# A two-layer graph network on one core: the order of one-hot transposes, score transposes and scans within a slot of the first layer

**Profile.** How to read it: one execution, slowest core, us unless ns; L and a number is a source line. 1 busy time by engine, 2 the same in 40 slices (tenths; PEclk the granted TensorE clock), 3 DMA queues, 4 the chain that set the end, 5 groups by cost and what they waited for, 6 DMA issues and landing times. The chain is left out here.

```text
span 1292.3 us, 22240 instructions
## 1 busy us (share of the span) xinstructions
PE 1147.3 (89%) x5219; PEld 880.2 (68%) x5219; DVE 1062.0 (82%) x2575; ACT 886.0 (69%) x2613; POOL 827.1 (64%) x864
## 2 busy tenths in 40 slices
PE   5897999999999999999998776999999999998985
PEld 4665677777777777777774454778778777777763
DVE  5675699999999999999997897678778767776786
ACT  2232698999899989988994485567667767565620
POOL 4005677777777777777760203777777777777775
PEclk9898999999999999999999887999999999999998
DMA  7125677777777777777763013333333333334353
GB/s 205 51 101 172 190 206 215 212 215 210 214 213 215 210 213 214 211 214 213 212 191 123 0 49 94 111 109 107 111 105 109 106 109 107 108 106 113 107 167 118
DMA packets 78767, 195.69 MB, mean 151 GB/s; under 512 B 15691, under 2 KB 34547, under 8 KB 78645
## 3 DMA queue, kind: packets, MB, share of 16 engines
q0 software_dynamic: 54000, 169.58, 47.1%
q1 hardware_dynamic: 21134, 21.50, 5.4%
q10 hardware_dynamic: 3510, 3.20, 0.7%
HBM read 180.98 MB, written 13.24 MB: 150 GB/s over the span
## 5 line engine op out<-in xcount | busy, mean ns | idle before, releaser
L734 POOL DMA_INDIRECT ring<-qv_tab,v_src x440 | 429.2, 975 | 216.3 <-issue 86.6
L1468 POOL DMA_INDIRECT y_ring<-y_tab,e_idx x381 | 373.0, 979 | 191.2 <-issue 78.0
L795 ACT ACTIVATE ring<-ring 128x65 f32<-128x65 f32 x1720 | 431.7, 336 | 0.0
L1567 PE MATMUL bank<-y_ring,hot 128*128 x880 | 243.8, 397 | 48.7 <-SPq L1491 30.5
L1617 DVE SCALAR_TENSOR_TENSOR kx<-bank,rdeg,kx 128x256 f32 x440 | 212.6, 483 | 83.1 <-PE bank L1567 75.6
L854 PE MATMUL bank<-kx,hotT 128*128 x880 | 235.4, 392 | 39.1 <-ACT hotT L752 37.8
L1548 PE MATMUL bank<-y_parts,src_hot 128*128 128x512 f32 x875 | 267.6, 436 | 0.0
L868 PE MATMUL bank<-ring,hot 128*128 128x265 f32 x880 | 259.9, 394 | 2.9 <-DVE acc L1050 2.4
L1502 ACT ACTIVATE src_hot<-src_off,piece_id 128x640 fp32r<-128x640 f32 x175 | 144.8, 828 | 135.8 <-DVE src_off L1584 87.5
L1567 PEld LDWEIGHTS bank<-y_ring,hot 128*128 128x128 f32 x880 | 163.3, 194 | 101.8 <-issue 73.3
L854 PEld LDWEIGHTS bank<-kx,hotT 128*128 128x128 f32 x880 | 160.8, 191 | 94.6 <-issue 73.6
(11 more groups left out here) (269 smaller groups left out, 967.6 us busy)
## 6 DMA issues: line engine op xcount, KB each, us to landing
ring<-qv_tab,v_src POOLq DMA_INDIRECT x440, 3.8
qv_tab<-qv_out SPq DMA_DIRECT2D x25, 264.0 KB, 2.0
y_ring<-y_tab,e_idx POOLq DMA_INDIRECT x381, 2.8
y_tab<-acc SPq DMA_DIRECT2D x12, 256.0 KB, 2.6
out_dram<-kx ACTq DMA_DIRECT2D x24, 128.0 KB
xs<-in_x_dram SPq DMA_DIRECT2D x4, 640.0 KB, 13.3
kx<-in_x_dram SPq DMA_DIRECT2D x4, 640.0 KB
src_i<-in_src_dram SPq DMA_DIRECT2D x35, 64.0 KB, 3.0
```

The source lines that it names most:

```text
L734: pool.indirect_dma_start(one_step(r, 0, PITCH), None, qv_tab, bass.IndirectOffsetOnAxis(ap=v_src[:, r:r + 1], axis=0)).then_inc(got[r % R ...
L795: A.activation(part, part, ACT.Copy, scale=one_step(r, EX + h, EX + h + 1)).then_inc(scaled, 1)
L1468: pool.indirect_dma_start(y_ring[:, e % RH, :], None, y_tab, bass.IndirectOffsetOnAxis(ap=e_idx[:, e:e + 1], axis=0)).then_inc(y_got[e % R ...
L1567: T_.matmul(bank[r % SB][:, 0:D], hot[:, r % HR, :], y_ring[:, bass.ds(places[r % LOADED], 1), :], start=True, stop=True).then_inc(sums_do ...
```

**Starting point.**

| | before |
|---|---|
| median of 3 runs | 1294.98 us |
| lowest and highest | 1290.94, 1295.92 us |
| the profiled execution's own time | 1294.26 us |
| its span in the trace | 1292.3 us |
| TensorE / VectorE / ScalarE / GpSimd busy | 89 / 82 / 69 / 64% of the span |
| gathers of the first layer, first to last start | 105.8 to 671.7 us |

**Task.**

```python
h = relu(layernorm(x))
q, k, v = (h @ W.T + b).reshape(n, 4, 64)        # for each of Wq, Wk, Wv
e   = einsum('ehd,ehd->eh', q[src], k[dst]) / 8
m   = segment_max(e, dst)
ex  = exp(e - m[dst])
agg = segment_sum(ex / segment_sum(ex, dst)[dst] * v[src], dst)
# ... gate with a skip product, layernorm, PReLU; x = x + that
# second layer: segment_sum(h[src] * edge_weight, dst) / degree, [.., h] @ W1.T + b1
```

**Modification.** In the first layer alone the order of instructions within a slot is changed; the set of operations stays. The one-hots are built three groups ahead instead of two, at the end of VectorE's slot, and transposed and copied two groups ahead instead of one, behind the first key product of the slot. Both halves of the key product, the score transpose at a chunk's end, the carrying back of the maxima, the row scan and the steps on the maxima change places, and the third sum of a slot is added ahead of the scans.

```diff
--- before.py
+++ after.py
@@ -796,29 +796,26 @@
 
                 act.wait_ge(tables_set, 1)
                 copy_hot(0)
+                copy_hot(1)
                 for g in range(GR + LAG - 1):
                     v = g - (LAG - 1)
                     if v >= 0:
                         if v % PER == 0:
                             exponentials(v // PER)
                         scale_v(v, 0)
-                        if v % PER > 0:
-                            scale_v(v, 1)
-                    if g + 1 < GR:
-                        copy_hot(g + 1)
-                    if v >= 0:
-                        if v % PER == 0:
-                            scale_v(v, 1)
-                            if v > 0:
-                                fade_of(v // PER)
+                        scale_v(v, 1)
+                        if v % PER == 0 and v > 0:
+                            fade_of(v // PER)
                         if v < SHARED:
                             scale_v(v, 2)
-                        if v < SHARED:
-                            scale_v(v, 3)
                     if g < len(KEYS_IN_SLOT):
                         for T in range(keys_by[g], keys_by[g + 1]):
                             act.wait_ge(keys_done, T - KEYS_AHEAD + 1)
                             A.copy(kx[:, T, :], sum_bank[T % 3][:, 0:D]).then_inc(keys_kept, 1)
+                    if g + 2 < GR:
+                        copy_hot(g + 2)
+                    if 0 <= v < SHARED:
+                        scale_v(v, 3)
                     if g < NG:
                         zero_acc(g)
                     if g % PER == 1 and g < GR:
@@ -909,6 +906,7 @@
                 pe.wait_ge(tables_set, 1)
                 tiles = load_node_tiles(pe, 0)
                 turn_hot(0)
+                turn_hot(1)
                 for m in range(PAIRS):
                     spread_k(0, m, tiles)
                 for g in range(GR + LAG):
@@ -923,12 +921,6 @@
                         turn_rows(g // PER - 1)
                     if v >= 0:
                         sum_v(v, 1)
-                    if g + 1 < GR:
-                        turn_hot(g + 1)
-                    if chunk_begins:
-                        carry_back(g // PER - 1)
-                    if v >= 0:
-                        sum_v(v, 2)
                     if g < len(KEYS_IN_SLOT):
                         for T in range(keys_by[g], keys_by[g + 1]):
                             make_keys(T)
@@ -938,12 +930,18 @@
                         if Q * (g + 2) > KEYS_AHEAD and g < LAG:
                             pe.wait_ge(keys_kept, min(NT, Q * (g + 2)) - KEYS_AHEAD)
                         spread_k(g + 1, 0, tiles)
+                    if g + 2 < GR:
+                        turn_hot(g + 2)
+                    if v >= 0:
+                        sum_v(v, 2)
+                    if chunk_begins:
+                        carry_back(g // PER - 1)
+                    if g + 1 < GR:
+                        spread_k(g + 1, 1, tiles)
                     if chunk_ends:
                         turn_scores(g // PER)
                     if v >= 0:
                         sum_v(v, 3)
-                    if g + 1 < GR:
-                        spread_k(g + 1, 1, tiles)
                     if v + 1 > 0 and (v + 1) % PER == 0 and v + 1 < GR:
                         spread_fade((v + 1) // PER)
                     if g % PER == 2 and g < GR:
@@ -1062,6 +1060,7 @@
                 V.tensor_copy(top[:, 0:1], starts[:, 0:1]).then_inc(tables_set, 1)
                 build(0)
                 build(1)
+                build(2)
                 tiles = coming = load_node_tiles(dve, 0)
                 for g in range(GR + LAG):
                     v = g - LAG
@@ -1084,44 +1083,41 @@
                         mask(g // PER)
                         if v >= 0:
                             add_sum(v, 1, tiles)
-                        if g + 2 < GR:
-                            build(g + 2)
-                        scan_on(g // PER)
                         if v >= 0:
                             add_sum(v, 2, tiles)
+                        scan_on(g // PER)
                         scan_back(g // PER)
                         if v >= 0:
                             add_sum(v, 3, tiles)
+                        if g + 3 < GR:
+                            build(g + 3)
                         continue
                     if g < GR:
                         multiply(g, 0)
+                    if v >= 0:
+                        add_sum(v, 0, tiles)
+                    if g < GR:
+                        multiply(g, 1)
                     if chunk_begins:
                         scan_rows(g // PER - 1)
                         top_of_both(g // PER - 1)
                     if v >= 0:
-                        add_sum(v, 0, tiles)
+                        add_sum(v, 1, tiles)
+                        add_sum(v, 2, tiles)
                     if g < GR:
-                        multiply(g, 1)
-                    if v >= 0:
-                        add_sum(v, 1, tiles)
+                        reduce(g)
                     if chunk_begins:
                         top_of_from(g // PER - 1)
-                    if g + 2 < GR:
-                        build(g + 2)
-                    if chunk_begins:
                         top_of_to(g // PER - 1)
-                    if v >= 0:
-                        add_sum(v, 2, tiles)
-                    if chunk_begins:
                         shift_scores(g // PER - 1)
-                    if g < GR:
-                        reduce(g)
                     if v >= 0 and v % PER == PER - 1 and v + 1 < GR:
                         coming = load_node_tiles(dve, (v + 1) // PER)
                     if chunk_begins and g >= 2 * PER:
                         open_top(g // PER - 1)
                     if v >= 0:
                         add_sum(v, 3, tiles)
+                    if g + 3 < GR:
+                        build(g + 3)
 
         stage.close()
         first_tables.close()
```

**Effect.** Change in run time: +1.9%.

The changed kernel took 1319.47 us (median of 8 runs, 1316.92 to 1322.06) against 1294.55 us for the kernel before (median of 8 as well): the ratio is 1.0192, 95% interval 1.0176 to 1.0208. It is slower by 25 us. The prediction was 1294 us with a range up to 1302.

What follows compares the result with a forecast made beforehand. The prediction took GpSimd's gather queue to bound the first layer's loop: 440 x 1.265 = 557 us against 566 measured, at most about 9 us to win. It expected 1 us of that, so 1294 us, range 1288 to 1302.

Steps and rivals of the forecast that it cites:

- The gathers bound the loop, all three engines stand behind them, so the sum is -1 us: First layer's loop: GpSimd's 440 gathers set the pace, VectorE, ScalarE and TensorE only lose idle time; change -1 us in all.
- 1.265 us a step, never a wait longer than the gap: GpSimd's gathers: 0.960 us busy plus 0.30 us issue gap, 5.06 us a slot; no wait for a sum over 0.3 us.
- Removed waits become other idle time: First layer's loop: removed waits of TensorE (27.5 us in 400), ScalarE (36.7) and perhaps VectorE (10.1) turn into other idle time.
- VectorE has only 0.19 us free in a slot, and adding a sum earlier makes it wait 0.3 us a slot: Strongest way to a loss: slot grows 0.1 us, 11 us over 110 slots, time 1306 us; slower by over 0.5% 0.17.
- Behind the last gather within 1 us: After the last gather (671.71 us) to sums at about 704 us: only one chunk's scans reordered, change within 1 us.

**Why the prediction was wrong.**

**The main cause.** The change puts five pairs of dependent additions side by side on VectorE in each chunk of five slots. An addition right behind an addition starts 0.64 us after it, an unrelated instruction 0.34 us after it. That is 1.5 us a chunk. With four of the five pairs parted on VectorE (in two slots by moving the build ahead of the fourth addition) and TensorE and ScalarE left as changed, the kernel took 1295.33 us instead of 1319.47, which is the time of the kernel before (ratio 1.0004, 0.9995 to 1.0014). With three such pairs put into the kernel before and nothing else it took 1304.32 us instead of 1294.11.

**"The gathers bound the loop, all three engines stand behind them, so the sum is -1 us": the step that failed.** The prediction's sum put at nothing what the new order adds to VectorE's own row of instructions. It added 1.80 us a chunk: 1.52 by the pairs, 0.58 by the steps on the maxima (0.25), neighbouring scans (0.10) and a wait for TensorE's sum (0.23), less 0.30 before the fade. Only 0.75 us, the wait before the row scan, was there to take it up. So the chunk grew from 25.56 to 26.63 us, past anything that the gathers need.

**"1.265 us a step, never a wait longer than the gap": a pace, but no proof of slack.** Twenty gathers at that pace are 25.30 us, and with the pairs parted the chunks came down to 25.39. In the kernel before a chunk was 25.56 us. The 0.26 us between stand in gathers that are recorded longer, one or two of twenty; 15 of the 16 over 1 us among 300 began during one of VectorE's builds of a one-hot and ended 0.83 us after it. No product waited for its rows to land: from the start of the second gather of a product to the product it was never under 5.07 us between 200 and 600 us, and 4.48 us once the additions stood between the products. The gathers also had no slack to lend. They follow the sums through the ring of 36 steps, and the closest came 0.27 us behind the end of its sum, as in the changed kernel, where they wait. The room was about 0.26 us a chunk on the side of a gain and nothing on the side of a loss. The number that tells it was there: 565.9 us from first to last gather against 557, which the prediction named and put down to what might be won.

**"Removed waits become other idle time": half right.** The wait before the row scan did go (1.35 to 0.60 us, -0.75 a chunk), and the build in front of the fade took off 0.30. Both were real gains on VectorE's row, and what the new order adds outweighed them: +1.05 by the intervals, +1.07 measured. Over the 18 chunks of 20 gathers that follow the first 80, which run before or while the sums set in, that makes 19 us, and the last gather is later by just that (671.7 to 690.8).

**"VectorE has only 0.19 us free in a slot, and adding a sum earlier makes it wait 0.3 us a slot": right in kind, too small.** This was the prediction's way to the other side, to 1306 us. The wait was 0.30 us for each of five pairs in five slots, and the named waits in the kernel before were 0.9 us a chunk, 0.18 a slot. The slot still grew by 0.21 us instead of 0.1: the new order also adds 0.06 us a slot beside the pairs, and of the free time 0.15 could be used. In the changed kernel busy time misleads altogether: VectorE is 94% busy there, against 96% before, though its row is full, as the waits between dependent neighbours count as idle. What has to be counted is the distance from start to start. The Trainium skill, "Perfetto Trace Analysis", section "DVE / Act Engine Instruction", states that the profiled end is the acknowledgement of the writes, while the next instruction may begin its prefetch when the execution ends. This trace agrees: 0.42 us long, 0.34 apart. The spacing of 0.64 us could be read in the kernel before, from the additions behind its last gather (686.16 and 686.79 us).

**"Behind the last gather within 1 us": missed.** From the last gather to the last addition it took 34.7 us instead of 32.2. There the shift of the scores comes 7.7 us after the mask (698.15 to 705.85), in the kernel before 5.7, as the maxima's steps stand behind the third sum, and ScalarE waited 3.83 us for it:

```profile
705.85 0.24 DVE L1016 TENSOR_TENSOR diff<-masked_s,top 128x80 f32<-128x80 f32 x1
706.12 0.64 ACT L777 ACTIVATE ring<-diff 128x16 f32<-128x16 f32 x5 [3.83 <-DVE diff L1016]
```

**What was not the cause.** TensorE's waits for late-built one-hots (24.8 us in 400) don't reach VectorE: in the changed kernel VectorE waited for TensorE 2.1 us in 400, 0.23 us a chunk by the starts. With three pairs parted and the one-hots still built last, 15 of the 25 us came back (1304.15 us). With VectorE's new order alone, where TensorE turns one-hots that are two slots old and waits for none, the kernel took 1341.80 us, more and not less. The same run shows that the new order on TensorE and ScalarE is a gain of 22 us once VectorE's order is the new one. The late maxima cost 11 us in the old order (1306.02 us); with the pairs parted they leave ScalarE waiting 19.0 us in 400 and the time unchanged. How the 1.37 us stall of one gather a chunk comes about in detail was not tried apart; it goes when the pairs go (longest wait 0.3 us).

**What to carry to other kernels.**

Before calling an engine free, add up the distances from start to start that its row would have in the new order, without its waits, and compare the sum with the loop's period: here 24.8 us without the wait before the row scan, and 1.8 us more for the new order, is 26.6 against 25.56. When the supposed bound's own pace is within 1% of the period, the gain is capped and the loss isn't. On VectorE, keep an unrelated instruction between two that depend on each other: a reordering that removes a wait of another engine may cost more by making dependent neighbours. When the order on one engine moves, the partners' order has to be judged with it, as VectorE's half alone cost twice the whole (48 us against 25).

**What the runs showed of the hardware.**

- VectorE, additions of 128x265 float32 from PSUM onto SBUF: an instruction that waits for the completion of its direct predecessor starts 0.64 us after it, an independent one 0.34 us after it, with a record of 0.42 us either way. For 128x80 operands the step is 0.26 instead of 0.14 us. The Trainium skill, "VectorE: DVE Perf Modes", section "The DRAIN you can't avoid", states that eight copies with a semaphore after each took as long as with one after the last, so that the semaphore costs nothing extra there. It is otherwise here for an addition that waits for the one ahead of it: parting four of five such pairs in each chunk took off 24 us, and the measurement decides.
- A reader of the page sees 0.21 us of idle time for such a wait; the cost is 0.30 us, as the overlap with the predecessor's record is lost too.
- In both kernels every gather on GpSimd (of those numbered 100 to 399) that began while VectorE was building a one-hot, an instruction with both inputs in SBUF, with 0.15 us or more still to go, ended 0.83 to 0.84 us after the build's end and took 1.01 to 1.45 us instead of 0.96. The gap before it is the usual 0.3 us, so no wait shows.
